# First attention and spiking stage of an eight-block transformer kernel, woven as four streams over the chunks

**Profile.** One profiled execution on the slowest core, in us unless ns is written; L12 is line 12 of the kernel. 1 busy time (PEld: TensorE's weight loads), 2 busy tenths in 40 slices (PEclk: granted clock), 3 DMA queues, 4 the chain that ended last, 5 costly groups with the idle time before them and its releaser, 6 DMA issues.

```text
span 2390.1 us, 36711 instructions
## 1 busy us (share of the span) xinstructions
PE 1776.3 (74%) x11966; PEld 1331.0 (56%) x12056; DVE 1043.9 (44%) x2807; ACT 696.6 (29%) x2187; POOL 589.3 (25%) x680
## 2 busy tenths in 40 slices
PE   6888888877757899854314777705688988888988
PEld 4666666655645666533213554403566766767866
DVE  3444544355443111164531111144567676776532
ACT  2223332332313111121101222202243444434444
POOL 1122221000000000026665666610112112221211
PEclk9999999888868999966656898955798999999999
DMA  3000010100002000010304777650000000000001
GB/s 117 4 4 4 4 65 4 38 0 0 0 26 90 0 0 0 0 71 10 88 1 100 203 202 198 158 182 16 14 12 14 16 12 5 16 8 3 4 1 35
DMA packets 83253, 103.03 MB, mean 43 GB/s; under 512 B 25824, under 2 KB 71776, under 8 KB 82400
## 3 DMA queue, kind: packets, MB, share of 16 engines
q1 hardware_dynamic: 66320, 84.44, 10.9%
q0 software_dynamic: 16864, 17.71, 4.1%
HBM read 84.56 MB, written 17.76 MB: 43 GB/s over the span
## 4 chain that ended last, share of the span: by engine, by line
PE 46%; issue 19%; DVE 13%; DMA 9%; POOL 7%; ACT 5%; DVEq 0%; POOLq 0%; SPq 0%; ACTq 0%; another core or an unknown queue 0%
PE bank L409 5%; PE bank L1013 3%; POOL slot_table L1459 3%; PE bank L1006 3%; DMA routed_sum<-space,scatter_rows 3%; DMA space<-normalised_rows,gather_rows 3%; PE bank L415 3%; PE bank L2108 3%; PE bank L2015 2%; PE bank L999 2%; PE bank L2061 2%; PE bank L402 2%; PE bank L980 2%; PE bank L425 1%; PE bank L2070 1%
## 5 line engine op out<-in xcount | busy, mean ns | idle before, releaser
L1459 POOL DMA_INDIRECT slot_table<-space x128 | 133.3, 1042 | 88.2 <-issue 39.2
L2319 POOL TENSOR_TENSOR space<-space 128x512 f32<-128x512 f32 x64 | 66.6, 1041 | 321.3 <-DVE space L2585 321.3
L2245 ACT ACTIVATE space<-space 128x128 f32<-128x128 f32 x256 | 99.3, 391 | 112.5 <-DVE space L2581 112.5
L265 POOL TENSOR_TENSOR rstd<-veps,mhalf 128x2 f32 (+1 forms) x41 | 28.5, 701 | 411.4 <-DVE veps L252 392.6
L530 ACT ACTIVATE space<-bank,space 128x128 f32<-128x128 f32 x256 | 90.2, 379 | 121.2 <-DVE space L599 121.2
L550 POOL TENSOR_TENSOR space<-space 128x512 f32<-128x512 f32 x64 | 66.3, 1041 | 196.4 <-DVE space L603 189.0
L1512 POOL DMA_INDIRECT routed_sum<-space,scatter_rows x64 | 102.4, 1601 | 44.5 <-ACT space L1441 15.5
L1143 DVE TENSOR_TENSOR space<-space 128x32 f32 (+1 forms) x127 | 24.4, 192 | 185.7 <-ACT space L1079 185.7
L1006 PEld LDWEIGHTS bank<-space,w_even 128*64 128x64 f32 x2048 | 70.0, 137 | 54.1 <-DVE space L1143 54.0
L1364 PE MATMUL bank<-ident,space 128*128 128x128 f32 x132 | 25.4, 294 | 100.5 <-DMA space<-normalised_rows,gather_rows 100.4
L1643 DVE TENSOR_TENSOR space<-space,bank 128x192 f32<-128x192 f32 x64 | 22.7, 355 | 163.2 <-ACT space L1432 163.2
(11 more groups left out here) (373 smaller groups left out, 4410.8 us busy)
## 6 DMA issues: line engine op xcount, KB each, us to landing
space<-in_w_gate_up SPq DMA_DIRECT2D x32, 768.0 KB, 4.5
space<-in_w_down SPq DMA_DIRECT2D x32, 256.0 KB, 5.0
ctxT<-in_ctxT SPq DMA_DIRECT2D x24, 256.0 KB, 2.8
w_even<-in_w_mqa SPq DMA_DIRECT2D x1, 5380.0 KB, 17.7
routed_sum<-zrow SPq DMA_DIRECT2D x2, 2176.0 KB, 11.5
space<-in_w_down SPq DMA_DIRECT2D x32, 128.0 KB, 5.3
space<-routed_sum SPq DMA_DIRECT2D x16, 256.0 KB, 3.3
w_odd<-in_w_spike SPq DMA_DIRECT2D x1, 3253.0 KB, 10.8
```

The source lines that it names most:

```text
L1459: pool.indirect_dma_start(table[:, :], bass.IndirectOffsetOnAxis(ap=slot[lane][:, b, k:k + 1], axis=0), rows_w[lane][:, b, k, :], None).th ...
L2245: last = nc.scalar.activation(prob4[:, t % 4, j, :], masked[:, t % 2, j, :], ACT.Exp, bias=sm4[:, 0, t % 4, j:j + 1], accum_out=sm4[:, 1, ...
```

**Starting point.**

| | before |
|---|---|
| median time | 2404.26 us |
| the profiled execution's own time | 2391.95 us |
| its span | 2390.1 us |
| PE busy | 1776.3 us (74%) |
| DVE busy | 1043.9 us (44%) |
| ACT busy | 696.6 us (29%) |
| POOL busy | 589.3 us (25%) |
| mean granted TensorE clock | 0.863 |

**Task.**

```python
def L0_xattn(x, ctx):            # 16 heads of 64, keys and values from ctx
    q, k, v = x @ Wq + bq, ctx @ Wk + bk, ctx @ Wv + bv
    out = softmax(q @ k.T / sqrt(64)) @ v          # for each head
    return merge_heads(out) @ Wu + bu

def L0_ffn(x):                   # the spiking stage
    spikes = sigmoid(x @ enc_w + enc_b)            # 512
    cont = spikes @ s2c_w + s2c_b                  # 64
    rh = relu(cont @ r_w1 + r_b1)
    topw, topi = top_k(softmax(rh @ r_w2 + r_b2), 2)
    comb = sum(one_hot(topi, 8) * normalised(topw))
    eh = relu(einsum('nd,edh->neh', cont, e_w1) + e_b1)   # all 8 experts, 256 wide
    moe_out = einsum('ned,ne->nd', einsum('neh,ehd->ned', eh, e_w2) + e_b2, comb)
    rates = sigmoid(moe_out @ c2s_w + c2s_b)
    dec = sigmoid(rates @ dec_w + dec_b)
    return (dec - mean(dec)) * rsqrt(var(dec) + 1e-5) * ln_g + ln_b
```

**Modification.** The loops of the two stages are replaced by four streams, each unrolled over the 8 chunks: `proj` (layer norm of the attention input, keys, queries and values), `attn` (the four pairs of units), `mixed` (the last piece of the output projection, the residual and its row statistics) and `spike` (the whole spiking stage of one chunk). A plan of times weaves them into one order for each engine. A chunk of attention is planned at 66 us (`TA`). The first projections of a chunk stand between the pairs of the chunk before, the rest between its own, and the spiking stage of a chunk begins 12 us of the plan after its attention slot ends, so it lies beside the attention of the next chunk. The output projection is cut into one piece for each pair, summed in one bank. Banks: two for scores and transposed probabilities, one for the products with the values, two for projections, one for the output, two for the spiking stage. The spiking stage has one set of buffers instead of two, placed behind those of attention. Its sigmoids become `tanh` at half the argument; for two of them the factor and offset of a half are applied by GpSimd, for the top-2 weights by VectorE, and for the last one they vanish in the layer norm, with 4 times the epsilon. Half of the copies of transposed probabilities move from VectorE to ScalarE. The wait of all engines between the two stages is gone. The context chunks have two buffers instead of one.

```diff
+    def woven(*parts):
+
+        due = [[at, p] for p in parts for at in [next(p, None)] if at is not None]
+        while due:
+            first = min(range(len(due)), key=lambda k: due[k][0])
+            when = next(due[first][1], None)
+            if when is None:
+                due.pop(first)
+            else:
+                due[first][0] = when
+
...
+    SK = 11400
+    spT = area("spT", [P, 4, TOK], SK)
...
-    SPIKE_LANE = 9238
-    spT = [area(f"spT{n}", [P, 4, TOK], 0 + n * SPIKE_LANE) for n in range(2)]
...
+    SC, VALS, JOB, MIXED, SPX, SPY = bank[0:2], bank[2], bank[3:5], bank[5], bank[6], bank[7]
+
+    def pair(p):
+
+        return p % 2, p // 2
+
+    JOBS = ["k0", "xT", "v00", "q0", "k1", "q1", "v10", "k2", "q2", "v01", "k3", "q3", "v11"]
+    stream("proj", pe=JOBS, act=["prep0", "prep1", "v00", "v10", "v01", "v11"],
+           dve=LN_STATS + ["k0", "xT", "q0", "k1", "q1", "k2", "q2", "k3", "q3"], pool=["rstd", "bu"])
+    stream("attn", pe=[n for p in range(PAIRS) for n in [f"S{2 * p}", f"S{2 * p + 1}"] + [f"mo{p - 1}"] * (p > 0) + [f"T{2 * p}", f"T{2 * p + 1}", f"PV{p}"]],
+           act=[n for p in range(PAIRS) for n in (f"exp{2 * p}", f"exp{2 * p + 1}", f"copy{2 * p + 1}")],
+           dve=[n for p in range(PAIRS) for n in (f"max{2 * p}", f"max{2 * p + 1}", f"rec{2 * p}", f"rec{2 * p + 1}", f"copy{2 * p}", f"o{p}")],
+           pool=[f"norm{t}" for t in range(UNITS)])
+    stream("mixed", pe=["mo3"], act=[], dve=["res"] + LN_STATS, pool=["rstd"])
+    stream("spike", pe=["xT", "e0", "e1", "s2c", "rh", "lg"] + [f"h{n}{half}" for n in range(EP) for half in range(2)]
+           + ["eo0", "eo1", "mT", "c0", "c1", "dec"],
+           act=["prep0", "prep1", "e0", "e1", "rh", "h0", "w", "h1", "h2", "h3", "c0", "c1", "dec"],
+           dve=["xT", "s2c", "lg", "mx0", "mx1", "ix0", "ix1", "ixf", "gap", "h0", "h1", "w", "w0", "p00", "p01", "p10", "p11", "comb", "h2", "h3"]
+           + ["a0", "m0", "r0", "a1", "m1", "r1", "mT", "dadd", "dbn0", "dbn1", "dag0", "dag1", "dveps", "dn0", "dn1", "g", "res"] + LN_STATS,
+           pool=["b", "e0", "e1", "c0", "c1", "drstd", "rstd"])
+    FRONT = ("proj", "attn", "mixed", "spike")
+    front_stats = {"proj": (bnst[0], mv[0], veps[0]), "mixed": (bnst[1], mv[1], veps[1]), "spike": (bnst4, mv4, veps4)}
+    half_bias = sem("half_biases_written")
+    AP = [16.5 * p for p in range(PAIRS)]
+    TA = 66.0
+    A_AT = [14.0 + TA * c for c in range(NCH)]
+    K_AT = [at + TA + 12.0 for at in A_AT]
+
+    def front_chunks(a, j, m, k):
+
+        ones_at = [(at, 1.0) for at in A_AT]
+        woven(chunks(m, ones_at), chunks(k, [(at, 1.0) for at in K_AT]), chunks(a, ones_at), chunks(j, ones_at))
+
+    def front_done(eng):
+        for st in FRONT:
+            for s in STREAMS[st]:
+                eng.wait_ge(s.sem, s.all(st))
+
+    def attn_weights_free(eng):
+        eng.wait_ge(*seen_by("proj", NCH - 1)[0]("v11"))
+        eng.wait_ge(*seen_by("mixed", NCH - 1)[2]("res"))
+
+    def job_at(c, name):
+
+        if c == 0 and name in ("k0", "xT", "v00", "q0", "k1", "q1", "v10"):
+            return -13.0 + 1.85 * JOBS.index(name)
+        p, late = {"k0": (2, 1.2), "xT": (2, 3.0), "v00": (2, 3.6), "q0": (2, 10.6), "k1": (3, 1.2), "q1": (3, 3.1), "v10": (3, 10.6),
+                   "k2": (0, 1.2), "q2": (0, 3.1), "v01": (0, 10.6), "k3": (1, 1.2), "q3": (1, 3.1), "v11": (1, 10.6)}[name]
+        return AP[p] + late - (TA if p >= 2 else 0.0)
+
+    def job_bank(c, name):
+
+        return JOB[(c * len(JOBS) + JOBS.index(name)) % 2]
+
+    def wait_job_bank(eng, c, name):
+
+        n = c * len(JOBS) + JOBS.index(name) - 2
+        if n >= 0:
+            PE, ACTS, DVE, POOL = seen_by("proj", n // len(JOBS))
+            last = JOBS[n % len(JOBS)]
+            eng.wait_ge(*(ACTS if last[0] == "v" else DVE)(last))
...
+    def attn_pe():
+        pe = nc.tensor
+        pe.sem_inc(pe_s.sem, LEAD)
+        begin_streams(pe, 0, FRONT)
+        pe.wait_ge(consts, 4)
+        pe.wait_ge(w_loaded["attn"], 16)
+
+        def project(c):
+            PE, ACTS, DVE, POOL = seen_by("proj", c)
+            done = own_signals("proj", 0)
+            for name in JOBS:
+                yield job_at(c, name)
+                if name == "k0":
+                    pe.wait_ge(ctxT_loaded[c % 2], c // 2 * 16 + 16)
+                if name == "xT":
+                    pe.wait_ge(attn_rest_loaded, 16)
+                    pe.wait_ge(*ACTS("prep1"))
+                if name == "q0":
+                    pe.wait_ge(*DVE("xT"))
+                wait_job_bank(pe, c, name)
+                dst = job_bank(c, name)
+                if name == "xT":
+                    for k in range(KD):
+                        for b in range(BC):
+                            last = nc.tensor.transpose(dst[:, (k * BC + b) * P:(k * BC + b + 1) * P], xn[0][:, b, k * P:(k + 1) * P], ident[:])
...
+        def mix_out(c, p, done):
+            b, u = pair(p)
+            pe.wait_ge(*seen_by("attn", c)[2](f"o{p}"))
+            for k in range(FAN * u, FAN * u + FAN):
+                last = nc.tensor.matmul(MIXED[:, b * D:(b + 1) * D], mT[:, k, b * P:(b + 1) * P], wu[:, k, :],
+                                        start=p == 0 and k == 0, stop=p >= 2 and k == HM - 1, skip_group_check=True)
+            last.then_inc(*done(f"mo{p}"))
+
+        def attend(c):
+            PE, ACTS, DVE, POOL = seen_by("attn", c)
+            QK, VS = seen_by("proj", c)[2], seen_by("proj", c)[1]
+            done = own_signals("attn", 0)
+            for p in range(PAIRS):
+                b, u = pair(p)
+                yield AP[p]
+                if p:
+                    pe.wait_ge(*DVE(f"copy{2 * p - 2}"))
+                    pe.wait_ge(*ACTS(f"copy{2 * p - 1}"))
+                elif c:
+                    pe.wait_ge(*DVE("copy6", back=1))
+                    pe.wait_ge(*ACTS("copy7", back=1))
+                if b == 0:
+                    pe.wait_ge(*QK("q3" if u else "q1"))
+                for j in range(FAN):
+                    for par in range(2):
+                        rows = slice(HD * par, HD * par + HD)
+                        last = nc.tensor.matmul(SC[par][:, j * P:(j + 1) * P], qT[rows, FAN * u + j, b * P:(b + 1) * P],
+                                                kT[rows, FAN * u + j, b * P:(b + 1) * P], start=True, stop=True)
+                        if j == FAN - 1:
+                            last.then_inc(*done(f"S{2 * p + par}"))
+                if p:
+                    yield AP[p] + 5.0
+                    if p == 1 and c:
+                        pe.wait_ge(*seen_by("mixed", c - 1)[2]("res"))
+                    mix_out(c, p - 1, done)
+                yield AP[p] + 9.4
+                for par in range(2):
+                    t = 2 * p + par
+                    pe.wait_ge(*POOL(f"norm{t}"))
+                    for j in range(FAN):
+                        last = nc.tensor.transpose(SC[par][:, j * P:(j + 1) * P], prob[:, t % 4, j, :], ident[:])
+                    last.then_inc(*done(f"T{t}"))
+                yield AP[p] + 12.6
+                pe.wait_ge(*DVE(f"copy{2 * p}"))
+                pe.wait_ge(*ACTS(f"copy{2 * p + 1}"))
+                pe.wait_ge(*VS(("v00", "v10", "v01", "v11")[p]))
+                if p or c:
+                    pe.wait_ge(*(DVE(f"o{p - 1}") if p else DVE("o3", back=1)))
+                for j in range(FAN):
+                    for par in range(2):
+                        rows = slice(HD * par, HD * par + HD)
+                        h = 2 * (FAN * u + j) + par
+                        last = nc.tensor.matmul(VALS[rows, j * P:(j + 1) * P], v[:, b, h * HD:(h + 1) * HD],
+                                                probT[:, par, j, :], start=True, stop=True)
+                last.then_inc(*done(f"PV{p}"))
...
+        def mixed(c):
+            yield TA + 5.0
+            mix_out(c, 3, own_signals("mixed", 0))
...
+            yield 1.6
+            if c == 0:
+                pe.wait_ge(w_loaded["spike"], 16)
+            pe.wait_ge(*ACTS("prep1"))
+            for k in range(KD):
+                for b in range(BC):
+                    last = nc.tensor.transpose(SPX[:, (k * BC + b) * P:(k * BC + b + 1) * P], xn[1][:, b, k * P:(k + 1) * P], ident[:])
+            last.then_inc(*done("xT"))
+            for n, dst in ((0, SPY), (1, SPX)):
+                yield (4.0, 5.9)[n]
+                pe.wait_ge(*(DVE("xT") if n == 0 else DVE("xT")))
+                if n == 0 and c:
+                    pe.wait_ge(*DVE("dadd", back=1))
...
+            yield 11.0
+            pe.wait_ge(*POOL("e1"))
...
+            for n in range(EP):
+                yield (18.5, 21.5, 24.5, 27.5)[n]
+                if n:
+                    pe.wait_ge(*ACTS(f"h{n - 1}"))
+                    pe.wait_ge(*DVE(f"h{n - 1}"))
+                else:
+                    pe.wait_ge(*DVE("lg"))
+                for e in range(2):
```

(134 more changed lines are left out.)

775 lines of the change are left out of this document (336 added, 439 removed).

**Outcome.** The edit saved 3.3% of the run time.

The changed kernel takes 2322.95 us (median of 4, 2320.72 to 2326.61) against 2404.97 us (median of 4, 2398.22 to 2406.85): 82.0 us less, a ratio of 0.9665 with a 95% interval of 0.9642 to 0.9688.

A forecast was written before the change was run, and what follows sets the result against it. TensorE was taken to set the pace: first residual at 98 us, seven chunks at 69.5 us to 582 us, then 58 us of spiking, ending near 640 instead of 688 us; 48 us gained, 2356 us, between 2334 and 2385 us.

The forecast's parts named there:

- The weave lets one stage fill the other's gaps: Attention (394 us) and spiking (274 us) in a row leave TensorE gaps; woven, they end near 640 us instead of 688.
- TensorE sets the pace, with about 64 us of work per chunk: Woven stretch: 42.1 us attention plus about 21.7 us spiking on TensorE per chunk; VectorE 39 us and ScalarE 26 us stay below.
- The later stage runs 5% over its plan, so this one takes 69.5 us: Later woven stage takes 71.3 us per chunk on a 68 us plan; same surplus on 66 us gives 69.5 us.
- The first residual comes at 98 us, from the plan's 14 and 73 us: First attention residual: about 11 us loading, 14 first projections, 73 to the residual, so 98 us instead of 72.6 us.
- The last spiking chunk stands alone, 58 us: After the last attention residual near 582 us, the last chunk's spiking chain takes about 58 us, ending near 640 us.
- The table loads are inside that: Table loads that the sigmoids cost, at most 15.4 us of ScalarE, are counted inside the 48 us gain.
- The clock: Spiking ran at clock 0.80 against attention's 0.98; at attention's clock its TensorE work falls from 25.0 to 21.7 us per chunk.
- The way to slower: Two banks and in-order engines let spiking delay attention pairs; chunk over 76 us, at 79 us about 2425 us; slower: 0.03.

**Why the prediction was wrong.**

The forecast was 2356 us, 48 us less than before; the kernel takes 2322.95 us, 82.0 us less. The direction and the resource were right, the source of most of the gain and the size were not.

**The main cause.** TensorE sets the pace of the new stretch, and the change keeps it supplied. The larger part of this is inside attention: two projection jobs, some of them of the next chunk, and a quarter of the output projection now stand between the scores of a pair and the transpositions of its probabilities, 5 to 6 us of work while the softmax runs. With attention's new streams alone and the old spiking stage behind them the kernel took 2346.01 us, 53.7 us less than the kernel before (2399.70 us); a chunk of attention took 41.0 us instead of 49.2, and TensorE's waits there fell from 45.1 to 10.4 us. When, in that kernel, the output projection was put back in one piece it took 2391.92 us, when the early projections were put back in front of their own chunk 2429.47 us, and with both, and half of the probability copies back on VectorE, 2504.19 us, while TensorE's wait for normalised probabilities grew from 4.9 to 27.2, 41.6 and 73.7 us. That last kernel is slower than the one before: there the scores of the next pair stood ahead of the transpositions and covered the softmax, which the new banks no longer allow. Running the spiking stage beside attention is the smaller part, about 24 us in time (2346.01 us without it, 2322.14 us for the weave with the same sigmoids), 33 us in the traces (the stages end at 636.8 and 603.6 us; the code behind them, the same in all, took 1703 to 1721 us in these traces). The split holds in this order, attention first; what the weave would give beside attention in its old order was not tried.

**"The weave lets one stage fill the other's gaps."** This step named one source of filling and left out the other. The forecast's total had no term of its own for attention filling its own gaps, although the work for it, seven projection jobs and three quarters of an output projection per chunk, stands in the diff, and waits that go away with it (12.6 us for the output projection, 12.5 us for the queries, 18.9 us ahead of the products with the values, up to 417 us) stand in the profile before. The Trainium skill, page "Perfetto Trace Analysis", section "Optimization Strategy", says of kernels whose most-contended engine changes over time that interleaving such regimes may help "in addition to optimizing within each regime". Here TensorE is the busiest engine of both stages, and the rearrangement within one of them was worth about twice the interleaving. The number itself failed in two terms of the sum, the length of a chunk and the start of the first residual (below).

**"TensorE sets the pace, with about 64 us of work per chunk."** Right, and nearly right in size. In the changed kernel TensorE is busy 435.4 of 466.7 us, 62.2 us per chunk. With half of the query projection left out that projection's busy time fell by 21.6 us, TensorE's wait for GpSimd rose by 5.2, and the stretch became 15.6 us shorter.

**"The later stage runs 5% over its plan, so this one takes 69.5 us."** This term failed. A surplus over a plan of times is no property of a kernel: a plan orders instructions and has no duration. The measured chunk was 68.2 us in the steady part and 59.4 for the last, 66.7 us on average. Seven chunks were priced at 484 us (98 to 582 us) and took 466.7: 17.3 us of the miss. About 2 us of that is rounding, as the later stage's 71.3 us for 68 gives 69.2 us for 66. TensorE's own figures were the better source: 62.2 us of work and 4.5 us of idle time per chunk (435.4 and 31.3 us over seven).

**"The first residual comes at 98 us, from the plan's 14 and 73 us."** The same mistake, and the other failed term, 17.5 us of the miss. It came at 80.5 us. In the first slot there is no spiking stage, and TensorE was busy 57.76 of the 60.5 us from 20 us on: the slot lasts about as long as its matmuls, and the tags of the plan say nothing of it.

**"The last spiking chunk stands alone, 58 us."** Right: 56.4 us, from 547.2 to 603.6 us, with TensorE busy 31.3 us at a clock of 0.71. The three terms, 17.5 + 17.3 + 1.6, make the 36.4 us by which the end of the stages was forecast too late (640 against 603.6 us).

**"The table loads are inside that."** Right that they add nothing: tanh in place of the sigmoids, with the halves on GpSimd and VectorE that come with it, was worth nothing that can be measured. With the sigmoids back in the woven kernel and the halves gone 55 table loads of 1283 ns appear, ScalarE is busy 72 us more, and the kernel takes 2322.14 us against 2322.95. The Trainium skill, page "ScalarE: Activation LUTs", section "What ACT_TABLE_LOAD costs", gives the same 1283 ns for a load, and adds about 1380 ns of drain to each switch. In this trace the busy time of ScalarE rose by 71.9 us, 55 x 1.283 = 70.6 us of it loads, and a load can stand without any gap between an exponential and a sigmoid: the exponential's last piece ends at 158.63 us, the load runs from 158.65 us for 1.28 us, and the sigmoid starts at 159.95. So the measured cost of a switch there is 1.30 us, without the drain.

**The clock.** The forecast let the spiking work shrink with the clock from 25.0 to 21.7 us per chunk. The direction was right and the size was about half: the 128x256 encoder matmuls went from 460 to 400 ns on average, as assumed, but the 64x256 matmuls of the experts went from 383 to 426 ns, and the rows of the spiking stage's matmuls together from 200.5 to 187.7 us, 1.6 us per chunk and not 3.3. TensorE's busy time up to the end of the stages fell from 545.7 to 528.2 us. That is 17.5 us of the 83.5, and 12.1 of them are already there with attention's new streams alone (533.6 us up to 636.8); the other 66.0 us are idle time. The spiking stage alone had a clock of 0.80 while TensorE was busy 73% of it (197.3 of 269.3 us), the woven stretch 0.98 at 93%. That agrees with the Trainium skill, page "TensorE: Matmul & The Clock Gate", section "Part 1: The HAM clock gate", by which the throttled state is the default and activity releases it.

**The way to slower.** The fear was that a spiking chain in two banks would hold up the pairs behind it, for more than 76 us per chunk. In the woven stretch TensorE's waits for the probabilities came to 14.2 us in seven chunks and those at the spiking stage's own steps to 12.0 us together, and a chunk stayed at 66.7 us.

**What to carry to other kernels.**

Before pricing an overlap of two stages, list what the bound engine waits for within each stage, and look in the diff for independent work that lands in those places; a few matmuls moved into a softmax's shadow were worth more here than a second stage beside it, counted in that order. When banks are given up, look for the order that they made possible, and for what has to fill its place. Price a woven schedule by the bound engine's work per slot plus its remaining waits, slot by slot (first, steady, last), and never by the tags of its plan. For work that is taken away use a group's busy time divided by its count, not the mean duration of one, where instructions overlap.

**What the runs showed that was not expected.**

- Placement, with half of the probability copies on another engine in the last step, moved the kernel from 2346.01 to 2504.19 us with the same matmuls, and attention's clock with it: 0.99 with TensorE busy 96%, 0.96 at 90%, 0.94 at 85%, 0.83 at 79%. The busy share alone doesn't give the clock: the kernel before had 0.99 at 87%.
- 55 table loads, 70.6 us on ScalarE between exponentials that TensorE's transpositions depend on, cost no measurable time at a ScalarE that was busy 38% (175.87 of 466 us) without them, the halves on GpSimd and VectorE going away at the same time.
- A 128x256 float32 matmul whose row shows a mean of 382 ns cost 240 ns of busy TensorE time in a dense stretch (47.9 us for 200).
